# The place of the next span's layernorm and of beta in a chunked linear-attention layer

## The edit

The V matmuls with their evacuations now come directly after the norm of k. Beta (matmuls, tanh, `fkbT`) follows them. The next span's layernorm statistics and scaling, which stood ahead of beta, now stand behind the folds and ahead of the chunk loop. No operation is added or taken away (`emit_fkb_unused` is never called).

```diff
-            if gspan + 1 < NB * NSPAN:
-                emit_ln_stats(*divmod(gspan + 1, NSPAN))
-                emit_ln_finish(*divmod(gspan + 1, NSPAN))
+            vjobs = [(lt, dc) for lt in range(4) for dc in range(2)]
+            vpend = []
+            def emit_vevac(lt, dc, pb):
+                P.op("scalar",
+                     (lambda lt, dc, pb: lambda e: e.copy(
+                         sb["vt"][:, lt * D + dc * 512: lt * D + (dc + 1) * 512],
+                         ps[pb][:, :]))(lt, dc, pb),
+                     reads=[pb], writes=[f"vt.{lt}.{dc}"], tag=f"vev{lt}.{dc}")
+            for i, (lt, dc) in enumerate(vjobs):
+                if i >= 3:
+                    emit_vevac(*vpend.pop(0))
+                pb = next_big()
...
+                vpend.append((lt, dc, pb))
+            for j in vpend:
+                emit_vevac(*j)
 
             gbt = new_gen()
...
                  reads=["betaT", "rnkT"], writes=["fkbT"], tag="fkbT")
-
-            vjobs = [(lt, dc) for lt in range(4) for dc in range(2)]
...
-            for j in vpend:
-                emit_vevac(*j)
 
             gfk = new_gen()
...
                          writes=[f"vt.{lt}.{dc}"], tag=f"vfold{lt}.{dc}")
+
+            if gspan + 1 < NB * NSPAN:
+                emit_ln_stats(*divmod(gspan + 1, NSPAN))
+                emit_ln_finish(*divmod(gspan + 1, NSPAN))
 
             for ci in range(2):
```

More of the change, by code:

```diff
@@ L604, in build_program @@
                 emit_vevac(*j)
+            gbt = new_gen()
+            P.op("tensor",
+                 (lambda gbt: lambda e: e.matmul(ps[gbt][0:16, :], sb["bb_row"][:, :],
+                                                 sb["ones_row"][:, :], start=True, stop=False))(gbt),
+                 reads=["ones_row", "bb_row"], writes=[gbt], tag="bseed")
+            for di in range(NT):
+                P.op("tensor",
+                     (lambda di, gbt, sp: lambda e: e.matmul(
+                         ps[gbt][0:16, :],
+                         sb["Wb"][:, di * H:(di + 1) * H],
+                         sb["xnT"][:, (sp * NT + di) * SPAN:(sp * NT + di + 1) * SPAN],
+                         start=False, stop=(di == NT - 1)))(di, gbt, sp),
+                     reads=[f"Wb.{di}"] + [f"xnT.{sp}.{di}.{lt_}" for lt_ in range(4)],
+                     writes=[gbt], tag=f"bmm{di}")
+            P.op("scalar",
+                 (lambda gbt: lambda e: e.activation(
+                     sb["betaT"][:, :], ps[gbt][0:16, :], AF.Tanh, scale=0.5))(gbt),
+                 reads=[gbt], writes=["betaT"], tag="btanh")
+            P.op("vector",
+                 lambda e: e.scalar_tensor_tensor(sb["fkbT"][:, :], sb["betaT"][:, :],
+                                                  1.0, sb["rnkT"][:, :],
+                                                  ALU.add, ALU.mult),
+                 reads=["betaT", "rnkT"], writes=["fkbT"], tag="fkbT")
             gfk = new_gen()
```

## The program it belongs to

```python
# x: (16, 2048, 1024), H = 16 heads of 64
xn = layernorm(x)
q = l2norm((xn @ Wq).reshape(B, L, H, 64))
k = l2norm((xn @ Wk).reshape(B, L, H, 64))
v = (xn @ Wv).reshape(B, L, H, 64)
beta = sigmoid(xn @ Wb + bb)
scores = tril(einsum('blhd,bthd->bhlt', q, k) * beta_of_t)
attn = einsum('bhlt,bthe->blhe', scores, v).reshape(B, L, 1024) @ Wo
ffn = clip((xn @ sign(weights).T) * scale + bias, -100, 100)
out = x + attn + ffn
```

## Baseline

| | before |
|---|---|
| median of 2 runs | 1091.33 us (1087.13 to 1095.52) |
| the profiled execution's own time | 1096.04 us |
| its span, slowest core | 1093.5 us (cores 1079.4 to 1093.5) |
| mean granted TensorE clock of the cores | 0.940 to 0.952 |
| TensorE busy | 886.3 us, 81% |
| VectorE busy | 478.0 us, 44% |
| ScalarE busy | 285.9 us, 26% |
| TensorE waiting for a V evacuation | 22.9 us, 7 times, longest 3.5 |
| TensorE waiting for a mask (L662 for L752) | 25.2 us, 24 times, longest 2.3 |

### Its profile

The page is one execution under the profiler, slowest core; times in us unless marked ns, Lnnn a source line. Parts: engine busy times, 40 slices in busy tenths (PEclk is TensorE's granted clock), DMA queues, the critical chain, the costliest instruction groups (busy, mean ns, idle before and its releaser), DMA issues.

```text
span 1093.5 us, 14780 instructions; the slowest of 8 cores (1079.4 to 1093.5 us)
## 1 busy us (share of the span) xinstructions
PE 886.3 (81%) x5320; PEld 390.9 (36%) x5320; DVE 478.0 (44%) x900; ACT 285.9 (26%) x520; POOL 60.3 (6%) x97
## 2 busy tenths in 40 slices
PE   0009854998989889998989978998989978999995
PEld 0003322533444334433444334433443334433442
DVE  1031445534555165624654346624653346622662
ACT  0013333323231332233132333133132333134110
POOL 9100000000000000000000000000000000000000
PEclk9999965899999999999899989999999989999898
DMA  8951013140033201330025002230125002210134
GB/s 158 163 90 70 0 39 97 20 136 1 1 78 78 77 1 42 76 116 1 16 62 138 17 1 58 58 117 1 21 57 155 0 1 58 59 39 1 39 78 115
DMA packets 21126, 63.90 MB, mean 58 GB/s; under 512 B 3648, under 2 KB 3648, under 8 KB 21056
## 3 DMA queue, kind: packets, MB, share of 16 engines
q0 software_dynamic: 11840, 29.40, 15.4%
q1 hardware_dynamic: 9216, 33.56, 8.5%
HBM read 54.60 MB, written 16.78 MB: 65 GB/s over the span
## 4 chain that ended last, share of the span: by engine, by line
PE 70%; DVE 9%; DMA 6%; ACT 5%; issue 4%; POOL 3%; DVEq 1%; ACTq 1%; POOLq 0%
PE pBig L481 21%; PE pBig L803 12%; PE pBig L785 10%; PE pBig L595 8%; PE T L662 5%; DMA scale_pp<-fsc 4%; PE T L734 4%; PE T L502 3%; PE pBig L796 2%; DVE vt L623 2%; DMA outt<-wf 2%; DVE sT L752 1%; PE T L716 1%; DVE bn L406 1%; DVE bn L410 1%
## 5 line engine op out<-in xcount | busy, mean ns | idle before, releaser
L752 DVE TENSOR_TENSOR sT<-T,mask 128x512 bf16<-128x512 f32 x256 | 163.9, 684 | 136.2 <-PE T L734 136.2
L595 PE MATMUL pBig<-Wv,xnT 128*128 128x512 bf16 x512 | 125.0, 407 | 22.9 <-ACT vt L584 22.9
L803 PE MATMUL pBig<-signT,xnT 128*128 128x512 bf16 x512 | 130.1, 400 | 0.0
L785 PE MATMUL pBig<-Wo,ctxT 128*128 128x512 bf16 x512 | 126.9, 393 | 0.0
L481 PE MATMUL pBig<-xnT,Wq 128*128 128x512 bf16 x512 | 123.1, 384 | 1.4 <-ACT xnT L455 1.4
L481 PE MATMUL pBig<-xnT,Wk 128*128 128x512 bf16 x512 | 120.2, 380 | 0.0
L723 ACT COPY fb<-T 128x512 f32<-128x512 f32 x64 | 38.3, 599 | 268.3 <-PE T L716 261.7
L662 PE MATMUL T<-sT,vt 128*64 128x256 bf16 x512 | 65.2, 299 | 29.7 <-DVE sT L752 25.2
L595 PEld LDWEIGHTS pBig<-Wv,xnT 128*128 128x128 bf16 x512 | 51.8, 103 | 95.7 <-issue 46.0
L449 PE MATMUL T<-ident,xn_nat 128*128 128x128 bf16 x256 | 19.2, 235 | 81.3 <-DVE xn_nat L437 79.4
L829 POOL DMA_DIRECT2D outt<-x x32 | 27.6, 862 | 872.2 <-DVE outt L820 872.2
(11 more groups left out here) (79 smaller groups left out, 782.7 us busy)
## 6 DMA issues: line engine op xcount, KB each, us to landing
xf<-x SPq DMA_DIRECT2D x32, 512.0 KB, 6.5
outt<-x POOLq DMA_DIRECT2D x32, 512.0 KB, 5.4
out<-outt SPq DMA_DIRECT2D x32, 512.0 KB, 2.7
outt<-wf POOLq DMA_DIRECT2D x8, 512.0 KB, 3.9
Wq<-wq POOLq DMA_DIRECT2D x8, 256.0 KB, 12.3
Wk<-wk POOLq DMA_DIRECT2D x8, 256.0 KB, 24.3
Wv<-wv POOLq DMA_DIRECT2D x8, 256.0 KB, 32.6
Wo<-wo POOLq DMA_DIRECT2D x8, 256.0 KB, 37.3
```

What stands on the lines that cost most here:

```text
L595: (lambda lt, dc, di, pb, sp: lambda e: e.matmul(ps[pb][:, :], sb["xnT"][:, (sp * NT + di) * SPAN + lt * 128: (sp * NT + di) * SPAN + (lt ...
L752: (lambda h01, st_base, gsc=gscs[h01]: lambda e: e.tensor_tensor(sb["sT"][:, (st_base + h01 * 2) * CK:(st_base + h01 * 2 + 2) * CK], ps[gs ...
L785: (lambda cs_, pt, lt, dc, pw: lambda e: e.matmul(ps[pw][:, :], sb["ctxT"][:, (cs_ * (H // 2) + pt) * CK + lt * 128: (cs_ * (H // 2) + pt) ...
L803: (lambda di, dc, span_lt, pyp, sp: lambda e: e.matmul(ps[pyp][:, :], sb["xnT"][:, (sp * NT + di) * SPAN + span_lt * 128: (sp * NT + di) * ...
```

## Forecast, written ahead of the run

TensorE bounds the kernel, but others release its queue around the change. Seven spans at +8.4 us (+59) and about +3 for the last: 1091 + 62 = 1153 us; predicted 1152 us, range 1130 to 1168.

## Measured

The edit cost 4.5% of the run time.

The changed kernel takes 1144.28 us (median of 11 runs) against 1094.21 us for the kernel before (median of 10 runs). The ratio is 1.0454, with a 95% interval of 1.0425 to 1.0484: slower by 1094.21 x 0.0454 = 49.7 us. One of the 11 runs was disturbed (1262.1 us); the ratio goes by undisturbed runs alone.

What follows compares the result with a forecast made beforehand.

Steps and rivals of the forecast that it cites:

- The wait that the change removes: V evacuations, seven spans with a successor: ScalarE's wait for the layernorm goes, about 3.5 us a span and a few slow matmuls.
- The tanh chain: Behind V and beta: table load (1.28), tanh (0.59), product, transposes and copies in series; first fold still 3.0 us earlier.
- the last span: The span without a layernorm: it only bears table load, tanh and product behind V, about +3 us.
- The first mask: Behind folds (4.9 us), layernorm (9.5) and a table load (1.28): starts at about 658.1 instead of 650.22, 7.9 us later.
- TensorE idle about 12 us: After the k transposes, before most scores: ScalarE's Ln stands ahead of the k_nat copies, so TensorE idles some 12 us.
- +8.4 us a span: Net loss claimed for each of the seven spans with a layernorm, +59 us together.
- the clock term: Queued output products run late behind the idle time, perhaps at the half clock: another 0.5 us.
- The strongest way to the other side: Queued output products and scores cover the layernorm, only removed waits count: about 1055 us; faster by over 2% given 0.03.

## Afterwards

### Why the prediction was right in direction and place, and a fifth too high

**The main cause.** A core works eight spans of 512 rows, and in all but the last it also does the next span's layernorm. That layernorm moved from under the V matmuls, where VectorE had nothing to do, to between the folds (VectorE's multiplication of V by beta and the norm of k) and the masks of the scores, where TensorE waits for VectorE. In the fifth span it takes VectorE from 676.29 to 687.01, with a table load of 1.28 us on ScalarE in the middle. With the layernorm alone moved there, beta still ahead of V, the kernel took 35.5 us more than before (ratio 1.0324); with both parts of the change it took 49.7 us more (1.0454). With the layernorm placed behind the V evacuations and everything else as changed, it took 28.0 us less than before (0.9744). So 78 us hang on this block's place.

**The wait that the change removes: right.** The prediction had V run unbroken in 13.99 us in place of a stop of 3.45 us and slow matmuls behind it. It did, in every span (111.9 us in eight). The kernel with the layernorm behind the V evacuations, which also has V unbroken and keeps the layernorm away from the masks, gains 28.0 us on the kernel before, still with the tanh chain behind V.

**The tanh chain: right in size per span, wrong for the last span.** With V ahead of beta, table load, tanh and product stand in series behind V and beta; the prediction took the first fold as 3.0 us earlier even so. Counted from the last matmul of the k norm, it starts at 671.47 - 651.48 = 19.99 us instead of 645.39 - 622.82 = 22.57: 2.6 us earlier. TensorE waits 2.93 us. With V ahead of beta alone, and the layernorm early, the kernel took 12.5 us more (1.0114); that kernel also has the V wait, 24.8 us in all. For the last span, which has no layernorm, the prediction passed the 3 us on to the end; the first mask there starts 2.7 us later, but the profile has +0.85 at the end. Before, TensorE waited for the first mask (1.93 us) and ran the next eight sign matmuls in 3.59 us:

```profile
1012.80 0.38 PE L662 MATMUL T<-sT,vt 128*64 128x256 bf16 x2 [1.93 <-DVE sT L752]
...
1014.79 3.59 PE L803 MATMUL pBig<-signT,xnT 128*128 128x512 bf16 x8
```

After, it reaches the mask late enough not to wait, and those eight take 1.90:

```profile
1055.97 0.25 PE L605 MATMUL T<-ident,fkbT 16*128 16x16 bf16 x4 [2.93 <-DVE fkbT L597]
...
1059.05 3.60 PE L785 MATMUL pBig<-Wo,ctxT 128*128 128x512 bf16 x8
...
1063.74 1.90 PE L803 MATMUL pBig<-signT,xnT 128*128 128x512 bf16 x8
```

**The first mask: right.** Predicted 7.9 us later in each of the seven spans. In the fifth span, counted as above, it starts at 35.53 us instead of 27.40: 8.1 us later. Over the seven spans it is 57.7 us in sum, 8.2 each (6.8 to 10.2). The Trainium skill ("ScalarE: Activation LUTs", section "What ACT_TABLE_LOAD costs") gives about 1283 ns for a load and about 1380 ns more for a drain. The trace agrees with the first, 1.28 us; of the second it shows nothing here, since the tanh starts 1.30 us after its load began (669.28 - 667.98).

**TensorE idle about 12 us: right in mechanism, not as a cause.** The prediction said that ScalarE's Ln ahead of the copies of the transposed k (k_nat) keeps TensorE from using the time; 11.04 us were measured in the fifth span. But with the layernorm put behind these copies, the kernel took 1.0519 times the time before, the first mask started just as late (33.66 us behind the k norm's factor in both), and TensorE waited 8.07 us for the next copy and 2.89 us for the mask. It is VectorE's queue that ends the stretch, with 1.97 us in it of waiting for ScalarE's Ln and Exp behind their table load.

**The step that failed: +8.4 us a span.** The prediction took the mask's delay of 7.9 us for the delay of the whole span and added 0.5 us for output products "at the half clock". Measured were 6.5 us a span on average, 45.7 us in seven instead of 59. The delay itself did arrive: over the seven spans the third head pair of the first chunk begins 55.3 us later, 7.9 each. What failed is that nothing behind it would give time back, and the sign of the clock term. TensorE's busy time outside the V matmuls did not rise by 3.5 us, it fell by some 3 (16.1 in all, 13.1 of it V): the Wo matmuls took 6.8 us more (126.9 to 133.7) and the k transposes 5.1 (17.8 to 22.9), but the sign matmuls took 6.8 less (130.1 to 123.3), and the context, state and bias matmuls 10.9 less. (Groups of matmuls overlap at their ends, so these figures do not add up exactly.) By place, the start of the second chunk gave back 6.0 us: before it took 8.41 to 8.64 us in five of the seven spans, after in one, and 6.96 in the others. A shorter wait in the norms (20.7 us before, 18.0 after) is most of the remaining 3.6. That the lower clock left the second chunk's start is seen; why is not shown.

The prediction's 1152 us also looks closer to the measured 1144.28 than its forecast was. It started from 1091, the median of two runs, where the comparison has 1094.21: it forecast a rise of 61 us, and 49.7 were measured. That this brought the two times some 3 us nearer is luck.

The fifth span shows how the sign comes about. Its third head pair begins 40.94 us behind the k norm instead of 33.53, +7.4, where the mask had been 8.1 late. Before, TensorE waited 1.93 us for the mask and then ran eight sign matmuls in 3.59 us:

```profile
651.05 0.38 PE L662 MATMUL T<-sT,vt 128*64 128x256 bf16 x2 [1.93 <-DVE sT L752]
...
652.83 3.59 PE L803 MATMUL pBig<-signT,xnT 128*128 128x512 bf16 x8
```

After, the slow stretch fell into the idle time and into the eight Wo matmuls that run next (3.60 us, 1.90 before), and the sign matmuls took 1.90. The granted clock of the changed kernel in five stretches of that span (V and beta; the tanh wait; transposes and the long wait; the Wo matmuls; the sign matmuls), with busy times, the clock, the DMA share and GB/s:

```profile
651.50:667.90 16.40, 16.40 (x74) 6.94 (x74) 0.41 (x1) 5.90 (x10) 0.00 (x0) 1.00 0.00 1
667.90:670.80 2.90, 0.00 (x1) 0.00 (x0) 0.68 (x1) 1.87 (x2) 0.00 (x0) 0.88 0.00 0
670.80:684.80 14.00, 2.93 (x24) 2.06 (x24) 11.10 (x23) 3.14 (x9) 0.00 (x0) 0.50 0.00 0
684.80:689.50 4.70, 4.70 (x17) 1.41 (x19) 3.49 (x6) 1.26 (x2) 0.00 (x0) 0.50 0.00 0
689.50:692.50 3.00, 3.00 (x18) 1.31 (x18) 1.62 (x3) 0.00 (x0) 0.00 (x0) 0.82 0.02 5
```

The clock is at its lower level, 0.50 or 1.2 GHz, for nearly 19 us, but for over 11 of them TensorE has nothing to run. So the mean granted clock fell (from 0.940 to 0.915 on the cores shown) while the busy time fell too, by 16.1 us: a low clock costs only what runs in it. The Trainium skill ("TensorE: Matmul & The Clock Gate", section "What's actually happening") says that the engine runs at 1.2 GHz when it has been idle and at 2.4 when busy. The trace agrees: 0.50 in the 14.00 us in which TensorE was busy for only 2.93, still 0.50 in the next 4.70, and 0.82 in the 3.00 behind them. In this case, then, the long idle stretch has to be charged with the slow matmuls in it and behind it and credited with those that were slow before and no longer are; the prediction did only the first. Of the 16.1 us, V gave 13.1 (125.0 to 111.9), which the prediction had counted with its 13.99 us; the other 3 are the sum above.

**The strongest way to the other side.** It supposed that TensorE had enough queued work to cover the layernorm, which would have given about 1055 us. It hadn't, as the 11.04 us of idle time show: the program emits the output products in groups of eight between the head pairs of the chunk loop, behind scores that themselves wait.

### What to carry to other kernels

With engines that work their queues in order, place a block of side work by what stands behind it in each queue that it touches. Here the same layernorm cost 78 us more between folds and masks than under the V matmuls behind the evacuations. When one wait is to be removed, move the waiting instruction only past what it blocks (here the layernorm's Ln past the V evacuations), not past the next thing that needs the engine. And the largest wait in the profile need not be the cause: ask which queue ends the stretch, and whether it would end sooner without that wait.

### What the runs showed of the hardware that was not expected

Where TensorE's slow stretches fall varies from span to span for the same instructions. At the start of the third span's second chunk the same work (from the first to the third head pair) took 8.50 us before and 6.96 us after. The timeline rows of before and after at this place:

```profile
438.69 0.38 PE L734 MATMUL T<-qT,kT 64*128 64x256 bf16 x3 [0.65 <-ACT xnT L455]
439.00 2.84 PE L785 MATMUL pBig<-Wo,ctxT 128*128 128x512 bf16 x8
```

```profile
463.36 0.38 PE L734 MATMUL T<-qT,kT 64*128 64x256 bf16 x3 [0.65 <-ACT xnT L455]
463.67 1.90 PE L785 MATMUL pBig<-Wo,ctxT 128*128 128x512 bf16 x8
```

And the windows of the two stretches, before and after (length, busy times, then the granted clock, the DMA share and GB/s):

```profile
436.86:445.36 8.50, 7.30 (x38) 2.84 (x38) 2.91 (x5) 3.19 (x4) 0.00 (x0) 0.80 0.53 123
```

```profile
461.53:468.49 6.96, 5.77 (x37) 2.40 (x38) 2.91 (x5) 3.19 (x4) 0.00 (x0) 1.00 0.67 151
```

The granted clock was 0.80 in one and 1.00 in the other, after the same short waits (0.31, 0.54 and 0.65 us). That is 1.5 us, and without it the third span would have lost 6.9 us, not 5.4. Such differences are, in part, why the seven spans lose between 5.0 and 8.8 us for one and the same change.

They are not evenly spread over the two kernels. The profiled executions have 56 such places, seven spans on each of eight cores. Before, 36 of them took 8.40 to 8.65 us; after, only 3 took 8.60, and the rest took 6.96 or 6.97. So in these profiles the gain at this place goes with the changed kernel and is no matter of a single span. In the kernel before, the cores of one execution differ in it (core 1 was slow here in the third span to the seventh, core 4 only in the third, fourth and seventh). What decides where a slow stretch falls was not tried.
